# When the routed rows of five tiles leave for DRAM: in pairs close together, or one per attention slot

### What does this kernel compute?

```
h = x + _attention(_rmsnorm(x, g1), wq, wk, wv, wo)
y = h + _moe(_rmsnorm(h, g2), w_router, wg, wu, wd)
# _moe: logits = xf @ w_router; the two largest of softmax(logits), normalised, weigh
#       wd[x]( silu(wg[x](t)) * wu[x](t) ) of those two experts; all other experts weigh 0
```

### Which lines change?

The moves get their own schedule. Instead of four steps of two DMAs there are eight steps `m0` to `m7` of one DMA, for every tile. Tiles 0, 1 and 2 issue one in each of eight slots, tile 3 its eight within six slots, and tile 4, whose place is known only in job 22, two in each of the last four slots. A move stands first at place 1 of its slot. For these five tiles POOL also waits, before each move, until PE has finished the scores of the following pair (`scores_ready`). The tiles 5 to 7 keep two DMAs at each place of `TAIL_AT` and have no such wait.

```
-         ROTARY: (((), ("lg",)), (("c0",), ("c1", "c2")), ((), ("rk",)), (("pl",), ("s0",)))},
-    -3: {SELF: (((), ()), ((), ()), ((), ()), ((), ())),
-         CROSS: (((), ()), ((), ()), ((), ()), ((), ())),
-         ROTARY: ((("s1",), ("s2",)), (("s3",), ()), ((), ()), ((), ()))},
+         ROTARY: (((), ("lg",)), (("c0",), ("c1", "c2")), ((), ("rk",)), (("pl",), ()))},
 }
-MOVES = ("s0", "s1", "s2", "s3")
+MOVES = tuple(f"m{m}" for m in range(2 * SUB))
+MOVE_SLOTS = {t: (0, 1, 2, 3, 4, 5, 6, 7) for t in range(3)}
+MOVE_SLOTS[3] = (0, 1, 1, 2, 3, 4, 4, 5)
+MOVE_SLOTS[4] = (0, 0, 1, 1, 2, 2, 3, 3)
+MOVES_AT = {}
+for t, slots in MOVE_SLOTS.items():
+    for name, slot in zip(MOVES, slots):
+        n = JOB_OF[t, ROTARY] + 2
+        MOVES_AT.setdefault(divmod(n * SUB + SUB - 1 + slot, SUB), []).append((name, JOB_OF[t, ROTARY]))
+PAIRS_BEFORE = {(name, TILE_OF[job]): min(n * SUB + p + 2, N_JOBS * SUB)
+                for (n, p), items in MOVES_AT.items() for name, job in items}
...
+    if place == 1:
+        yield from MOVES_AT.get((n, p), ())
-    for away in (-3, -2, -1, 1, 2):
+    for away in (-2, -1, 1, 2):
...
-                s = MOVES.index(name)
+                s, k = divmod(MOVES.index(name), 2)
                 pool.wait_ge(rows_known, t + 1)
                 pool.wait_ge(doubled, t + 1)
-                for k in range(2):
-                    G.indirect_dma_start(...)
+                if t in MOVE_SLOTS:
+                    pool.wait_ge(scores_ready, PAIRS_BEFORE[name, t])
+                G.indirect_dma_start(...)
```

More of the change, by code:

```diff
@@ L153 @@
          CROSS: (((), ()), ((), ()), ((), ()), ((), ())),
-         ROTARY: (((), ("lg",)), (("c0",), ("c1", "c2")), ((), ("rk",)), (("pl",), ("s0",)))},
-    -3: {SELF: (((), ()), ((), ()), ((), ()), ((), ())),
-         CROSS: (((), ()), ((), ()), ((), ()), ((), ())),
-         ROTARY: ((("s1",), ("s2",)), (("s3",), ()), ((), ()), ((), ()))},
-}
-MOVES = ("s0", "s1", "s2", "s3")
+         ROTARY: (((), ("lg",)), (("c0",), ("c1", "c2")), ((), ("rk",)), (("pl",), ()))},
+}
+MOVES = tuple(f"m{m}" for m in range(2 * SUB))
[7 more added lines that the diff above has]
+        MOVES_AT.setdefault(divmod(n * SUB + SUB - 1 + slot, SUB), []).append((name, JOB_OF[t, ROTARY]))
+assert all(n < N_JOBS for n, p in MOVES_AT)
+PAIRS_BEFORE = {(name, TILE_OF[job]): min(n * SUB + p + 2, N_JOBS * SUB)
+                for (n, p), items in MOVES_AT.items() for name, job in items}
 CHOICE = ("c0", "c1", "c2")
@@ L183, with moves @@
 LAST = N_JOBS - 1
+def moves(k, n):
+    return tuple((name, n) for name in MOVES[2 * k:2 * k + 2])
 TAIL_AT = {
@@ L191 @@
     5: (("lg", LAST - 1),),
[L192 to L195, removed]
+    6: (("pl", LAST - 2), *moves(0, LAST - 2)),
+    7: (*moves(1, LAST - 2), ("c0", LAST - 1)),
+    8: (*moves(2, LAST - 2), ("c1", LAST - 1)),
+    9: (*moves(3, LAST - 2), ("c2", LAST - 1)),
     11: (("rk", LAST - 1),),
     12: (("ap2", LAST),),
[L198 to L201, removed]
+    13: (("pl", LAST - 1), *moves(0, LAST - 1)),
+    14: (*moves(1, LAST - 1), ("hT", LAST)),
+    15: (*moves(2, LAST - 1), ("lg", LAST)),
+    16: (*moves(3, LAST - 1), ("c0", LAST)),
     17: (("c1", LAST),),
@@ L204 @@
     20: (("rk", LAST),),
[L205 to L208, removed]
+    22: (("pl", LAST), *moves(0, LAST)),
+    23: (*moves(1, LAST), ("tb0", LAST)),
+    24: (*moves(2, LAST), ("tb1", LAST), ("tb2", LAST)),
+    25: (*moves(3, LAST), ("tb3", LAST)),
     26: (("tb4", LAST),),
@@ L1509, in use @@
             elif name in MOVES:
-                s = MOVES.index(name)
+                s, k = divmod(MOVES.index(name), 2)
                 pool.wait_ge(rows_known, t + 1)
                 pool.wait_ge(doubled, t + 1)
-                for k in range(2):
-                    G.indirect_dma_start(out=moved_dram, in_=moved[t % 2][:, k, s, :], in_offset=None,
-                                         out_offset=bass.IndirectOffsetOnAxis(ap=pos_i[t % 2][:, k, s:s + 1], axis=0))\
-                     .then_inc(rows_moved[t % 2], 16)
+                if t in MOVE_SLOTS:
+                    pool.wait_ge(scores_ready, PAIRS_BEFORE[name, t])
+                G.indirect_dma_start(out=moved_dram, in_=moved[t % 2][:, k, s, :], in_offset=None,
+                                     out_offset=bass.IndirectOffsetOnAxis(ap=pos_i[t % 2][:, k, s:s + 1], axis=0))\
+                 .then_inc(rows_moved[t % 2], 16)
             elif name in ("qr", "kr"):
```

### What did one profiled run look like?

One profiled execution on the slowest core, in us unless ns is written; L12 is line 12 of the kernel. 1 busy time (PEld: TensorE's weight loads), 2 busy tenths in 40 slices (PEclk: granted clock), 3 DMA queues, 4 the chain that ended last, 5 costly groups with the idle time before them and its releaser, 6 DMA issues.

```text
span 735.4 us, 29927 instructions
## 1 busy us (share of the span) xinstructions
PE 621.6 (85%) x12373; PEld 483.2 (66%) x12373; DVE 507.6 (69%) x1205; ACT 380.2 (52%) x765; POOL 254.9 (35%) x361
## 2 busy tenths in 40 slices
PE   4798799999999987999898896957887686899990
PEld 2466576766666655666665665636887686899990
DVE  4387687878887874789677786847465456466773
ACT  3365466566666643576462653413645353576650
POOL 6011011101211433244616436162165655344441
PEclk9699999999999986999899998966799797899995
DMA  4404600101001010010101001000121122122545
GB/s 126 118 18 136 181 19 18 32 15 43 4 24 36 6 39 23 24 29 25 42 11 38 26 10 38 17 31 11 34 59 51 55 63 70 55 65 61 163 144 158
DMA packets 44966, 38.99 MB, mean 53 GB/s; under 512 B 11249, under 2 KB 37425, under 8 KB 44833
## 3 DMA queue, kind: packets, MB, share of 16 engines
q1 hardware_dynamic: 36432, 24.22, 11.3%
q0 software_dynamic: 4320, 8.92, 3.4%
q10 hardware_dynamic: 4080, 3.93, 1.8%
HBM read 18.75 MB, written 12.01 MB: 42 GB/s over the span
## 4 chain that ended last, share of the span: by engine, by line
PE 57%; DVE 17%; issue 11%; ACT 4%; another core or an unknown queue 4%; DMA 4%; SPq 2%; POOL 1%; ACTq 0%; DVEq 0%; POOLq 0%
PE ps_s L766 10%; PE ring L1137 9%; PE ring L1099 7%; PE ps_s L1125 7%; PE ring L1153 6%; DVE rmax L1321 5%; DVE shifted L1325 5%; PE ring L774 4%; PE ring L1013 3%; PE ring L1022 3%; PE ps_s L1112 2%; PE ring L1079 2%; PE ring L1075 2%; DVE stats L1345 1%
## 5 line engine op out<-in xcount | busy, mean ns | idle before, releaser
L1182 ACT ACTIVATE probsT<-ring 128x512 f32<-128x512 f32 x192 | 105.2, 594 | 176.7 <-PE ring L1137 162.6
L1321 DVE TENSOR_REDUCE rmax<-ps_s 128x16 f32<-128x1024 f32 x96 | 117.3, 1222 | 41.2 <-PE ps_s L1125 33.1
L1325 DVE TENSOR_TENSOR shifted<-ps_s,rmax 128x1024 f32<-128x1024 f32 x96 | 117.6, 1225 | 9.9
L766 PE MATMUL ps_s<-room 128*128 128x128 f32 x852 | 116.4, 290 | 5.0 <-ACT room L808 3.7
L1137 PEld LDWEIGHTS ring<-const,shifted 128*128 128x128 f32 x768 | 89.2, 149 | 46.8 <-issue 42.8
L1137 PE MATMUL ring<-const,shifted 128*128 128x128 f32 x768 | 113.7, 295 | 6.9 <-DVE shifted L1325 3.2
L766 PEld LDWEIGHTS ps_s<-room 128*128 128x128 f32 x852 | 109.2, 205 | 7.3 <-issue 7.3
L1153 PEld LDWEIGHTS ring<-vbd,probsT 128*32 128x32 f32 x6144 | 67.6, 112 | 69.9 <-issue 49.6
L730 POOL DMA_INDIRECT y_dram<-room x71 | 71.4, 1005 | 103.5 <-DVE room L865 95.7
L1153 PE MATMUL ring<-vbd,probsT 128*32 128x18 f32 x6144 | 79.4, 188 | 32.8 <-issue 25.9
L856 DVE SCALAR_TENSOR_TENSOR room<-room,ps_s 128x384 f32<-128x384 f32 x71 | 39.3, 553 | 65.8 <-ACT room L820 43.6
(11 more groups left out here) (174 smaller groups left out, 897.9 us busy)
## 6 DMA issues: line engine op xcount, KB each, us to landing
room<-kS SPq DMA_DIRECT2D x96, 64.0 KB
room<-moved_dram SPq DMA_DIRECT2D x71, 65.0 KB
room<-y_dram ACTq DMA_DIRECT2D x10, 256.0 KB
room<-in_x SPq DMA_DIRECT2D x8, 256.0 KB, 4.1
cin<-in_ctx SPq DMA_DIRECT2D x8, 192.0 KB, 3.8
w_exp<-in_L_ffn_wg SPq DMA_DIRECT2D x1, 1536.0 KB, 8.4
w_exp<-in_L_ffn_wu SPq DMA_DIRECT2D x1, 1536.0 KB, 11.8
w_exp<-in_L_ffn_wd SPq DMA_DIRECT2D x3, 512.0 KB, 12.0
```

Source lines behind the costliest of these rows:

```text
L766: last = mm(bank[r][:, k * P:(k + 1) * P], w, xbT[r], start=True, stop=True)
L1182: nc.scalar.activation(probsT[p % 2][:, 4 * g:4 * g + 4, :], ring[u.bank][:].rearrange("p (k c) -> p k c", c=P), ACT.Exp, scale=SCALE)\
L1321: V.reduce_max(rmax[p % 2][:].rearrange("p (g k) -> p g k", g=GROUPS), ps_s, AX.X).then_inc(rmax_ready, 1)
L1325: V.tensor_tensor(shifted[p % 2][:].rearrange("p (g k) s -> p g k s", g=GROUPS), ps_s, rmax[p % 2][:].rearrange("p (g k) -> p g k", g=GROU ...
```

### How long did it take before?

| | us |
|---|---|
| timed runs, median (lowest to highest) | 690.07 (688.97 to 691.48) |
| the profiled execution, span from its first to its last instruction | 735.4 |
| PE busy in it | 621.6 (85%) |
| DVE busy | 507.6 (69%) |
| ACT busy | 380.2 (52%) |
| POOL busy | 254.9 (35%) |
| POOL, issue of 64 row moves (L1514) | 62.7 |
| PE, `attend` matmuls (L1153) | 79.4 |
| DVE, maximum and shift of a pair (L1321, L1325), mean of one | 1.222 and 1.225 |

### What did the forecast say?

The prediction took attention to be bound by PE, with DVE close behind. Its terms, 0 - 5.2 + 0 + 1.5 = -3.7 us from 690.07, gave 686.4, forecast as 686.5 us, range 661 to 692.5.

### What happened to the run time?

The kernel now needs 1.1% less time.

| | before | after |
|---|---|---|
| timed runs, median (lowest to highest), us | 689.28 (683.54 to 695.34), 20 runs | 682.6 (677.59 to 690.51), 20 runs |
| ratio to before, 95% interval | | 0.9894 (0.987 to 0.9918) |
| span of the first profiled execution, us | 735.4 | 680.2 |

The change makes the kernel 1.06% faster, 7.3 us (5.7 to 9.0). The forecast was 686.5 us with a range from 661 to 692.5, and 3.7 us of gain: the time lies within the range, and the gain is twice the one forecast.

The account below looks back on a forecast made before the run.

Parts of the forecast that it names:

- Step 2: PE's pauses in `attend` beside the moves of tiles 0 to 4: up to 47 us at stake, taken as 0.
- My estimate for the moves: From 260 to 500 us PE was idle 34.7 us, 27 extra against the stretch without moves; 47 us at stake altogether.
- The clock forecast: In the next profile PE's granted clock between 260 and 500 us would be near 1.00; it was 0.89.
- Rival A: The pauses beside the moves are real and occur in timed runs too: 658 us, chance 0.26.
- Step 3: Moves in POOL's queue at a job's start delay the layer norm PE needs: -5.2 us, between 0 and -7.4.
- sign of proof: The nine-step norm on POOL should start at the end of its statistics, where it had started 2.1 us late.
- Step 4: Moves waiting on POOL for PE's scores cost 0, hidden by DVE's 2.4 us; some 4 us if three norms were hit.
- Step 5: At attention's end tile 4's last two moves delay ACT's `ap2` and the experts: +1.5 us, bounds 0 and +4.
- Rival B: The whole delay of `ap2` reaches the experts' start, with nothing won in step 3: 694 us, chance 0.15.

Follow-up runs that it names:

- experiment 2: The changed kernel with POOL's queue back in exactly the old order, keeping single-DMA steps and the new waits for scores; ratio to the kernel before 1.0037.
- 3: The changed kernel with its new order on POOL but without the waits for scores ahead of the moves; 686.45 us, ratio to the kernel before 0.9893.
- 6: The changed kernel with three plain additions on POOL ahead of `qT`, for the jobs behind tiles 2 to 4; 687.98 us, ratio to before 0.9967.
- 7: The changed kernel with one plain addition on POOL ahead of the RMS norm, for the jobs behind tiles 2 to 4; 684.88 us, ratio to before 0.9935.
- run 10: The changed kernel with the move of each job's second pair put behind that pair's RMS norm instead of ahead of it; ratio to the kernel before 0.9897.

### Why was the forecast right, and where it was off?

**Step 2, the pauses: right in its value, wrong in its reason, and helped by luck.** I took 0 for 47 us, because 735.4 - 47 was the time of a timed run. The value 0 is right: without such pauses a second execution of the same kernel spans 689.3 us. The reason given, that recording causes them, is not borne out by it. The sum of 47 us for the stretch with the moves is a coincidence too. The odd execution is 46.1 us longer than the second, but only 34.6 of them lie between slots 52 and 95 (260.05 against 225.48); 11.9 lie behind the first block of the experts, where I priced nothing. My estimate for the moves was too high because I held it against the stretch without moves, at a clock of 1.00 and 1.26 of 40 us idle: PE is idle 27.3 of 240 us in the second profile too, at 0.94, with no such pauses. (The 0.45 for what PE loses at the lower clock came from no row, but is near what rows show now: scores and transposes at 1.16 and 1.93 us instead of 0.69 and 1.09 lose 0.41 and 0.44.) The stall that the Trainium skill describes ("NOTIFIC — the notification-queue block", section 7.1) is thus not shown here as a cost of every recorded run, and no row names it. What disturbed the first one is open. The clock forecast fell with it: the mean of 260 to 500 us is 0.94 in both kernels, not near 1.00. Rival A (658 us) had nothing to win.

**Step 3, POOL's queue: the mechanism is right, the sizes in part.** The forecast saw the late norm through the disturbed trace. Its sign of proof came: the norm starts at the end of its statistics, and PE waits 1.25 instead of 3.30 us. Experiments 2, 3, 6 and 7 show that it is the order, not the waits and not the transfers. It left out three things. The RMS norm one slot later is such a path too, and the old order put two moves in its way. The clock falls behind a wait of about 3 us, which makes it dearer than its length. And a wait of 1.9 us appears in the slots of tile 3, which takes back most of what was won there. Slot by slot, against the second profile of the kernel before (the tiles are those whose moves stand in the slots):

| stretch | before, us | after, us | after once more | without waits (3) | forecast of the difference |
|---|---|---|---|---|---|
| slots 52 to 68, tile 0 | 81.43 | 80.60 | 79.20 | 80.69 | 0 |
| slots 68 to 74, tile 1 | 29.80 | 28.63 | 27.90 | 28.11 | -1 |
| slots 74 to 86, tile 2 | 63.09 | 60.32 | 60.03 | 60.70 | -2.1 |
| slots 86 to 90, tile 3 | 23.22 | 22.58 | 25.49 | 22.29 | -2.1 |
| slots 90 to 95, tile 4 | 27.94 | 27.51 | 27.79 | 27.86 | 0 |
| slot 95 to the first block | 6.86 | 8.81 | 8.61 | 8.59 | +1.5 |
| all | 232.34 | 228.45 | 229.02 | 228.24 | -3.7 |

**Step 4, the waits cost nothing: right.** Without them the ratio is the same (0.9893 against 0.9894).

**Step 5, the end of attention: right.** ACT's `ap2` lies 8.0 us behind the last scores (forecast 6 to 7, 3.0 before), and starts 472.74 - 470.18 = 2.56 us after the start of the second move, whose landing it waits for (forecast 1.4 to 2.4). The first block comes 12.3 instead of 10.5 us behind the scores: +1.8 for +1.5. Rival B had this price with nothing won in step 3, and step 3 was won. The Trainium skill ("DMA: Bandwidth & Descriptors", anatomy of one DMA) gives a DMA by the gpsimd path a fixed cost of about 2.0 us; the 2.56 us, counted from the start of POOL's issue, are somewhat more.

**The sum.** From slot 52, ahead of the first move, to the first block of the experts the kernel after is 3.3 to 4.1 us shorter in these profiles. That meets the forecast of 3.7, but its parts differ from the forecast's, tile 3's above all. The timed runs give -7.3 (-9.0 to -5.7), so 3 to 4 us are not located, and at least 1.6 of them are outside the noise of the times. The profile of the kernel before that all of this leans on may be a short one in that stretch: experiment 2, with the same order on POOL, takes 237.35 us there, 5.0 more. So the mechanism of step 3 is shown, and what it is worth lies between 3 and 9 us; about half of the timed gain stays open. That the measured 682.6 us lie well inside the range, with twice the gain that was forecast, is owed to the width of that range (31.5 us), which rival A had set.

### What carries over to other kernels?

A DMA that a compute engine issues is an instruction in that engine's queue: count what stands behind it that another engine waits for. In this kernel one move ahead of the RMS norm cost PE 0.16 us, and four between the keys and the queries, ahead of the layer norm, some 2. A wait taken away at one place is worth what the whole stretch gets shorter, not its own length: here a new wait and the clock moved the price both ways. A span far above the timed median calls for a second profile before any pause in it is explained or priced. To tell whether a queue or the transfers in it cost time, leave the transfers and put plain work of the same length in the queue.

### What did the runs show of the hardware that was not expected?

- POOL's issue of an indirect DMA of 128 rows starts 0.30 us behind the one before it, but 0.91 us behind the last small instruction of a norm on POOL (470.18 and 468.84 in the first timeline of the end of attention), so a lone move behind a norm takes some 2 us of POOL's queue, not 1.3.
- A small DVE instruction that started beside such an issue ended only with POOL's work. In seven profiles it took 1.76 to 1.79 us and ended within 0.04 us of the addition that follows the issue on POOL (here 470.69 + 1.78 = 472.47 and 471.17 + 1.28 = 472.45); in run 10, where another move follows, it took 0.41 us and ended with the issue (474.12 and 474.15). In the six profiles in which POOL issued nothing there it took 0.15 us. After, and then the kernel before in its second profile:

```profile
470.69 1.78 DVE L621 TENSOR_SCALAR ended<-ends 1x8 f32<-1x8 f32 x1
471.17 1.28 POOL L1520 TENSOR_TENSOR room<-hres,room 128x512 f32<-128x512 f32 x1
```

```profile
479.42 0.15 DVE L606 TENSOR_SCALAR ended<-ends 1x8 f32<-1x8 f32 x1
```

- One execution of 735.4 us, with 17.0 us of pauses at `attend` beside the moves, stands against thirteen other profiles from 678.5 to 695.4 us without them. Its cause stays open.
